# Fewer powers in the last norm, the last residual put into PSUM first, and a new instruction order

### Which function is being tuned?

```python
x = layernorm(x + gat(x, adj))        # attention by exp, three weight products, relu
x = layernorm(x + heads(x, adj))      # 8 heads, tanh of masked scores, relu
x = layernorm(x + weigh(x, adj))      # one softmax weight for each node
h = relu(adj @ (x @ W1) + b1)
h = relu(adj @ (h @ W2) + b2)
x = layernorm(x + adj @ (h @ W3) + b3)

def layernorm(x, eps=1e-05):
    m = mean(x, -1)
    v = var(x, -1)
    return (x - m) / sqrt(v + eps)
```

### What was edited?

It does four things. Lanes 0 to 2 take one power on GpSimd for both graphs in the last norm, and so one aggregation step. In the last lane VectorE writes `x3 + b3` for both graphs into the PSUM places of the last products, which add to it; the identity product and one `c_sum` are gone, and the last lane's W3 products and outputs use places in banks of lanes 0 and 1, with waits for these lanes' sums. Two more filler products stand ahead of the second weight's products. The lists of all engines are put into a new order, of which the parts around the end and around the low parts of the weights are shown.

```diff
-        WARM = 10, 0, 2
+        WARM = 10, 0, 4
+        def s3_at(t, b):
+            return (l1.half(1, 1), l0.half(0, 1))[b] if t is l3 else t.half(b, 1)
+        def out_at(t, b):
+            return (l3, l0)[b].half(0, 0) if t is l3 else t.half(b, 0)
+        def scale_step(n, t, graphs):
+            return t.at(1, graphs[-1] + 1 if n == 3 and t is l3 else 1)
...
 def c_s3(t, b):                                   # TensorE
     pe.wait_ge(h_hi_ready[2], t.at(1))
-    if b == 1:
+    if t is l3:
+        pe.wait_ge(y_ready[3], (l0, l1)[b].at(G, 2 - b))
+    elif b == 1:
         pe.wait_ge(h_ready[2], t.at(1))
-    high_rows(t.half(b, 1), t.h2_hi, b, W_S3, D, True)
+    high_rows(s3_at(t, b), t.h2_hi, b, W_S3, D, True)
...
-def c_x3(t, b):
-    pe.wait_ge(x3b_ready, t.at(1))
-    pe.matmul(t.half(b, 0), ident[:], t.yb[:, b, :], start=False, stop=False, skip_group_check=True)
 def c_out(t, b):
     pe.wait_ge(s_ready[3], t.at(G, b + 1))
-    pe.matmul(t.half(b, 0), t.adj[:, b, :], t.s[:, b, :], start=not t.by_bank(b), stop=True,
+    if t is l3:
+        pe.wait_ge(x3b_ready, t.at(1))
+    pe.matmul(out_at(t, b), t.adj[:, b, :], t.s[:, b, :], start=t is not l3, stop=True,
...
 def c_x3b(t):                                     # VectorE
     dve.wait_ge(b3_loaded, 16)
     dve.wait_ge(x_ready[2], t.at(1))
-    dve.tensor_tensor(t.yb, t.x3, b3_rows[:].unsqueeze(1).broadcast_to([P, G, D]), ALU.add)\
-       .then_inc(x3b_ready, 1)
+    if t is l3:
+        dve.wait_ge(s_ready[2], t.at(1))
+        dve.wait_ge(y_ready[3], l0.at(G, 1))
+        for b in range(G):
+            op = dve.tensor_tensor(out_at(t, b), t.x3[:, b], b3_rows[:], ALU.add)
+    else:
+        op = dve.tensor_tensor(t.yb, t.x3, b3_rows[:].unsqueeze(1).broadcast_to([P, G, D]), ALU.add)
+    op.then_inc(x3b_ready, 1)
...
-            norm_scale(3, l0, [0])                # GpSimd, and so for l1 and l2
-            norm_scale(3, l0, [1])
+            norm_scale(3, l0)
...
             c_s3(l3, 1)                           # TensorE's last steps
-            c_x3(l3, 1)
+            c_s3_lo(l3, 1)
             c_out(l3, 0)
-            c_s3_lo(l3, 1)
             c_out(l3, 1)
...
             norm_stats(1, l1)                     # VectorE, middle
-            norm_aggr(1, l0)
-            lo_of_weights(6)
+            b_x2_lo(l0)
             norm_aggr(1, l1)
-            norm_rows(1, l0)
+            lo_of_weights(5)
             norm_rows(1, l1)
-            lo_of_weights(4)
-            b_x2_lo(l0)
             a_scores(l2, 0)
             a_scores(l3, 0)
+            lo_of_weights(6)
...
             norm_stats(3, l2, [1])                # VectorE's last steps
-            norm_aggr(3, l2, [0])
-            norm_aggr(3, l2, [1])
-            norm_rows(3, l1, [1])
-            c_sum(l3, 0)
+            norm_aggr(3, l2)
             norm_stats(3, l3, [0])
             norm_aggr(3, l3, [0])
+            norm_rows(3, l1, [1])
+            norm_stats(3, l3, [1])
             norm_rows(3, l2, [0])
-            norm_stats(3, l3, [1])
             norm_aggr(3, l3, [1])
             norm_rows(3, l2, [1])
             norm_rows(3, l3, [0])
```

More of the change, by code:

```diff
@@ L793, in _ @@
             a_y2(l1, 1)
-            a_xw1(l1, 0)
             has_consts()
             a_si(l0)
+            a_xw1(l1, 0)
+            a_si(l1)
             has_bias_rows()
@@ L799, in _ @@
             a_xw0(l0, 0)
-            a_si(l1)
-            a_xw0(l1, 0)
+            a_xw1(l1, 1)
             a_ty2(l0, 0)
             a_ty2(l0, 1)
-            a_xw1(l1, 1)
             a_xw0(l0, 1)
+            a_rt(l0)
+            a_xw0(l1, 0)
             a_ty2(l1, 0)
-            a_rt(l0)
             a_ty2(l1, 1)
+            a_tz(l0)
+            a_rt(l1)
+            a_xw0(l1, 1)
             a_y2(l2, 0)
-            a_rt(l1)
-            a_tz(l0)
             a_y2(l2, 1)
-            a_xw0(l1, 1)
             a_tz(l1)
+            a_y2(l3, 0)
+            a_si(l2)
+            a_y2(l3, 1)
             a_xw1(l2, 0)
-            a_y2(l3, 0)
-            a_y2(l3, 1)
-            a_si(l2)
+            a_x1t(l0)
             a_xw1(l2, 1)
-            a_x1t(l0)
             a_xw1(l3, 0)
[L822 to L825, removed]
             has_weights(3)
             a_xpt(l0)
+            a_si(l3)
+            a_xpt_lo(l0)
+            a_x1t(l1)
+            a_ty2(l2, 0)
             a_ty2(l2, 1)
-            a_xpt_lo(l0)
+            a_xp(l0)
             a_xpt(l1)
             a_xpt_lo(l1)
+            a_xw1(l3, 1)
             has_c()
             a_xct(l0)
-            a_xp(l0)
+            a_xct(l1)
             a_xp(l1)
             a_rt(l2)
-            a_xct(l1)
             a_ty2(l3, 0)
@@ L842, in _ @@
             a_xw0(l2, 1)
+            a_rt(l3)
             a_tz(l2)
-            a_rt(l3)
             a_scores(l0, l1, 1)
@@ L848, in _ @@
             a_tz(l3)
+            a_x1t(l2)
             a_xht(l0, 0)
             a_xht(l0, 1)
+            a_xpt(l2)
+            a_xpt_lo(l2)
+            a_xh(l0)
             a_xht(l1, 0)
             a_xht(l1, 1)
-            a_xh(l0)
-            a_x1t(l2)
-            a_xh(l1)
+            a_xp(l2)
             a_x1t(l3)
-            a_xpt(l2)
-            a_xpt_lo(l2)
+            a_xct(l2)
             a_xpt(l3)
             a_xpt_lo(l3)
-            a_xct(l2)
-            a_xp(l2)
+            a_xh(l1)
+            b_x2t(l0)
             a_xp(l3)
             a_xct(l3)
-            b_x2t(l0)
-            a_scores(l2, l3, 0)
             has_weights(4)
             b_qkv(l0, 0)
+            a_scores(l2, l3, 0)
             b_qkv_lo(l0, 0)
@@ L895, in _ @@
             b_qkv_lo(l2, 1)
[L896 to L903, removed]
             has_weights(6)
             c_s2(l0)
+            b_x2t(l3)
+            c_ak(l2)
             c_s2_lo(l0)
+            b_qkv(l3, 0)
+            c_wt(l2)
+            b_qkv_lo(l3, 0)
+            b_qkv(l3, 1)
             c_ax(l1)
+            b_qkv_lo(l3, 1)
             c_h2(l0)
@@ L911, in _ @@
             c_h1_lo(l1)
[L912 to L917, removed]
             has_weights(7)
             c_s3(l0, 1)
+            c_wt(l3)
+            c_s3(l0, 0)
+            c_s3_lo(l0, 0)
+            c_s2(l1)
+            c_ax(l2)
+            c_s2_lo(l1)
+            c_out(l0, 0)
+            c_h1(l2)
             c_h1_lo(l2)
             c_h2(l1)
-            c_s3_lo(l0, 0)
             c_s3_lo(l0, 1)
             c_s2(l2)
-            c_out(l0, 0)
             c_ax(l3)
@@ L938, in _ @@
             c_out(l1, 0)
-            c_s3(l2, 0)
-            c_s3_lo(l2, 0)
+            c_s3(l1, 1)
+            c_s3_lo(l1, 1)
             c_h2(l3)
@@ L1095, in _ @@
             xa_hi(l0, [1])
+            start()
             split_weights(0, 1)
@@ L1106, in _ @@
             a_exp(l0)
-            a_xw1(l0)
-            split_weights(3)
+            xa_hi(l2)
             a_exp(l1)
             xa_hi(l3)
+            split_weights(3)
             a_xw1(l1)
             a_y2(l2)
-            split_weights(5)
             a_y2(l3)
+            split_weights(4)
+            a_x1_hi(l0)
             a_exp(l2)
             a_xw1(l2)
-            split_weights(7)
-            a_x1_hi(l0)
+            a_xpt(l0)
             a_x1_hi(l1)
-            a_xpt(l0)
-            a_xw1(l3)
+            a_xp(l0)
             a_xpt(l1)
             a_exp(l3)
-            a_xp(l0)
+            a_xct(l0)
+            a_xw1(l3)
+            a_xct(l1)
             a_xp(l1)
-            a_xct(l0)
-            a_xct(l1)
             a_tanh(l0, 0)
+            split_weights(6)
             a_tanh(l1, 0)
             a_tanh(l0, 1)
+            a_x1_hi(l2)
             has_biases()
@@ L1133, in _ @@
             a_xht(l0)
+            a_xpt(l2)
+            a_x1_hi(l3)
+            split_weights(5)
+            a_xct(l2)
             a_xht(l1)
[L1135 to L1139, removed]
             a_xpt(l3)
-            a_xct(l2)
             a_xp(l2)
+            b_x2_hi(l0)
             a_xp(l3)
             a_xct(l3)
-            b_x2_hi(l0)
+            b_qk(l0)
+            b_x2_hi(l1)
             a_tanh(l2, 0)
-            b_qk(l0)
             a_tanh(l3, 0)
-            b_x2_hi(l1)
             a_tanh(l2, 1)
@@ L1152, in _ @@
             a_xht(l2)
+            b_qk(l1)
             a_tanh(l3, 1)
-            b_qk(l1)
             a_xht(l3)
+            split_weights(7)
             c_ax_hi(l0)
-            start()
             b_x2_hi(l2)
             c_exp(l1)
+            c_h(l0, 1)
+            c_h_hi(l0, 1)
             b_qk(l2)
             b_x2_hi(l3)
-            c_h(l0, 1)
-            c_h_hi(l0, 1)
+            c_s2(l0)
             c_exp(l2)
-            c_s2(l0)
             b_qk(l3)
@@ L1171, in _ @@
             c_h(l1, 1)
+            c_exp(l3)
+            c_s3(l0, 0)
             c_ax_hi(l2)
-            c_exp(l3)
             c_s2(l1)
@@ L1228, in norm_stats @@
                 for b in graphs:
```

(99 more changed lines are left out.)

76 lines of the change are left out of this document (37 added, 39 removed).

### Where does the old version spend its time?

The page is one execution under the profiler, slowest core; times in us unless marked ns, Lnnn a source line. Parts: engine busy times, 40 slices in busy tenths (PEclk is TensorE's granted clock), DMA queues, the critical chain, the costliest instruction groups (busy, mean ns, idle before and its releaser), DMA issues.

```text
span 110.3 us, 2451 instructions; the slowest of 8 cores (109.0 to 110.3 us)
## 1 busy us (share of the span) xinstructions
PE 101.5 (92%) x922; PEld 93.8 (85%) x922; DVE 85.4 (77%) x232; ACT 63.1 (57%) x143; POOL 16.2 (15%) x38
## 2 busy tenths in 40 slices
PE   7966999999999999999999799999999999999930
PEld 7966999999999897879978668799999999999810
DVE  0502766798884898989897799998999865799991
ACT  2704728240729725669756784458488686887210
POOL 7000000002200000230510002220220020033470
PEclk9999999999999999999999999999999999999995
DMA  3899999700000000000000000000000000002224
GB/s 91 192 243 260 334 299 235 265 5 3 0 6 0 0 0 6 0 3 6 0 0 0 0 6 0 0 3 6 0 0 0 0 0 6 0 0 74 69 92 146
DMA packets 5094, 6.48 MB, mean 59 GB/s; under 512 B 854, under 2 KB 3292, under 8 KB 5084
## 3 DMA queue, kind: packets, MB, share of 16 engines
q1 hardware_dynamic: 4652, 5.95, 19.0%
q10 hardware_dynamic: 432, 0.39, 1.2%
HBM read 5.29 MB, written 1.05 MB: 57 GB/s over the span
## 4 chain that ended last, share of the span: by engine, by line
PE 60%; DVE 20%; DMA 6%; issue 5%; POOL 3%; ACT 2%; SPq 1%; POOLq 1%; DVEq 0%
DMA w_raw<-in_pack 6%; PE ps L453 6%; DVE space L1347 5%; PE ps L411 5%; PE ps L412 4%; PE ps L413 4%; PE ps L432 4%; PE ps L433 4%; POOL rs L1578 3%; DVE stats L1237 3%; PE ps L437 3%; PE ps L534 3%; PE ps L462 3%; PE ps L470 3%; PE ps L464 3%
## 5 line engine op out<-in xcount | busy, mean ns | idle before, releaser
L1578 POOL TENSOR_TENSOR rs<-mv,neg_half 128x2 f32<-128x2 f32 (+1 forms) x20 | 14.2, 716 | 90.8 <-DVE mv L1246 90.8
L411 PE MATMUL ps<-w_hi,split 128*128 128x256 f32 (+1 forms) x48 | 14.9, 311 | 1.8 <-ACT w_hi L981 1.8
L432 PE MATMUL ps<-w_lo,split 128*128 128x256 f32 (+1 forms) x48 | 14.8, 327 | 0.0
L412 PE MATMUL ps<-w_lo,split 128*128 128x256 f32 (+1 forms) x48 | 13.6, 283 | 0.0
L413 PE MATMUL ps<-w_hi,split 128*128 128x256 f32 (+1 forms) x48 | 13.5, 281 | 0.0
L433 PE MATMUL ps<-w_hi,split 128*128 128x256 f32 (+1 forms) x48 | 13.4, 299 | 0.0
L1256 DVE TENSOR_SCALAR space<-space,mv,rs 128x256 f32<-128x256 f32 x31 | 11.3, 403 | 1.7 <-POOL rs L1578 1.5
L1046 ACT ACTIVATE space<-space 128x1024 f32<-128x1024 f32 x8 | 8.5, 1057 | 7.2 <-DVE space L1347 6.9
L1237 DVE BATCH_NORM_STATS2 stats<-space 128x6 f32<-128x256 f32 x31 | 11.8, 417 | 0.4
L991 ACT ACTIVATE space<-ps 128x512 f32<-128x512 f32 x16 | 9.1, 600 | 3.7 <-PE ps L437 2.0
L411 PEld LDWEIGHTS ps<-w_hi,split 128*128 128x128 f32 x48 | 9.2, 192 | 2.0 <-ACT w_hi L981 1.9
(11 more groups left out here) (101 smaller groups left out, 230.6 us busy)
## 6 DMA issues: line engine op xcount, KB each, us to landing
space<-in_pack SPq DMA_DIRECT2D x7, 256.0 KB, 6.7
w_raw<-in_pack SPq DMA_DIRECT2D x5, 256.0 KB, 7.3
out<-space SPq DMA_DIRECT2D x8, 128.0 KB, 1.9
space<-in_pack SPq DMA_DIRECT2D x6, 128.0 KB, 6.4
w_raw<-in_pack ACTq DMA_DIRECT2D x3, 128.0 KB, 3.1
w_raw<-in_pack SPq DMA_DIRECT2D x1, 384.0 KB, 6.7
wv_cols<-in_pack SPq DMA_DIRECT2D x1, 262.5 KB, 6.8
w_raw<-in_pack SPq DMA_DIRECT2D x1, 128.0 KB, 6.5
```

Source lines behind the costliest of these rows:

```text
L411: pe.matmul(dst, left[1], right[0], start=start, stop=False, skip_group_check=True)
L412: pe.matmul(dst, left[0], right[1], start=False, stop=False, skip_group_check=True)
L432: pe.matmul(dst, hi[:, c, b, :], w_low, start=start and c == 0, stop=False, skip_group_check=True)
L1578: pool.tensor_tensor(t.rs[n][:, part], t.mv[n][:, part, 1], neg_half[:, part], ALU.pow)\
```

### What were the times without the change?

| what | value |
|---|---|
| two timed runs | 112.27 and 125.27 us |
| the profiled execution, its own time | 112.12 us |
| its span, slowest core | 110.3 us |
| spans of the 8 cores | 109.0 to 110.3 us |
| TensorE busy | 101.5 us (92%) |
| VectorE busy | 85.4 us (77%) |
| ScalarE busy | 63.1 us (57%) |
| GpSimd busy | 16.2 us (15%) |

### Did it help?

The kernel needs nearly the same time, 0.44% more.

The changed kernel takes 112.44 us (median of 27 runs), the kernel before 112.01 us (median of 26). The ratio of the undisturbed runs is 1.0044, with a 95% interval from 1.0027 to 1.0061: about 0.5 us slower, where 0.8 us faster was forecast. The profiled execution took 112.55 us; its cores span 109.5 to 110.8 us.

The account below looks back on a forecast made before the run. The prediction took TensorE to set the pace over most of the span, with about 4.1 us behind its last product unchanged. 112.2 - 0.9 + 0.2 - 0.1 = 111.4 us, between 109.6 and 112.8 us.

Parts of the forecast that it names:

- TensorE bounds the kernel, and the 4.1 us behind its last product stay as they are: Over most of the span TensorE, 92% busy, sets the pace; order of statistics, power, last rows and store stays, about 4.1 us.
- 0.9 us off TensorE: At the end, the last lane's identity product (0.43 us) and a 0.47 us wait for ScalarE's copy leave TensorE's path.
- VectorE gives back 0.2 us: At the end VectorE loses one sum but writes the residual in two operations; last statistics can queue, costing 0.2 us.
- The two fillers cost nothing: Ahead of the second weight's products, two more fillers fit into the 1.76 us wait behind the old ones: no cost.
- The low parts of the weights move, 0.1 us either way: On the chain ahead of the masked scores, moved low parts change 0.1 us either way; the sum subtracts 0.1 us.
- The merged powers are off the path: In the last norm, the merged powers lie off the path that sets the end; no time was given for them.
- The strongest way to a slower kernel: Low part ahead of lane 1's second-norm rows, last lane's products awaiting sums: TensorE stalls 2 us beyond savings, 113.6 us.

Follow-up runs that it names:

- The one run made for it: Changed kernel without the last lane's residual, one row operation moved ahead, lane 2's W3 products and outputs on TensorE in the old order; 1.0048 of the kernel before.

### Why was the prediction wrong?

The forecast was 111.4 us, 0.8 us faster than the kernel before; measured were 112.44 us against 112.01 us, a ratio of 1.0044 (1.0027 to 1.0061).

**The main cause.** The new order takes back more than the change saves. Counted from the first score product, as means of the 8 cores, there are four parts:

- In the middle of the kernel TensorE comes 0.56 us later to lane 0's first product with W1 (34.00 us, not 33.44 us), with the same steps ahead of it.
- From there to its last product it needs 33.81 us, not 34.62 us. These 0.81 us fit what the change takes off its end: the identity product (0.43 us), and the idle time ahead of the last output (0.47 us, now 0.04 us). So it ends 0.25 us earlier.
- VectorE ends its last rows 2.47 us behind TensorE's last product, not 1.97 us: 0.50 us lost.
- The store behind the last rows ends after 2.56 us, not 2.37 us: 0.19 us lost.

Together that is 0.44 us slower.

The third part comes from the spacing of TensorE's last outputs. Lane 2's last output ends 0.91 us later than before (65.93 us, not 65.02 us), 0.56 us of which come from the middle, and VectorE's sum of that graph waits for it. Behind that sum VectorE works 4.24 us without a gap. Before it was 4.90 us; the residual in PSUM gives most of the difference, as the one sum that the last lane still had is gone (4.30 us with that part alone). 0.91 us later and 0.66 us shorter is 0.25 us later: the last rows end at 70.28 us, not 70.03 us. Four outputs now end within 2.6 us (65.24 to 67.81 us), before within 4.1 us (63.97 to 68.06 us). One graph asks VectorE for a sum, statistics, an aggregation and a row operation, starting 0.34, 0.34, 0.1 to 0.2 and about 0.33 us apart, 1.1 to 1.2 us in all; a graph of the last lane needs no sum now, but its row operation reads PSUM and takes 0.54 us, so it comes to about 1.0 us. Outputs that end 1.4 us apart on average, as before, leave VectorE room for that; outputs 0.9 us apart do not. In the last part, the last five row operations end within 2.0 us instead of 3.3 us on average; in seven variants with the same order the time from the last one to the end of its store was 2.59 to 2.75 us.

What is shown of this: with two row operations behind lane 2's sum shortened by 0.24 us together, the last rows came 0.26 us earlier and TensorE's end did not move. With the last lane's residual left out, 0.67 us of VectorE's work ahead of that sum, the sum started at 66.04 us and the last rows ended at 70.29 us, as in the changed kernel; with a row operation moved ahead as well it was the same. So TensorE's output sets the start of that sum, and VectorE's work behind it the end. With the residual in PSUM put into the kernel before, in its old order, TensorE ended where the changed kernel ends, and the last rows came 0.40 us earlier than in the changed kernel; it took 0.9989 (0.9962 to 1.0016) of the kernel before.

What is not shown: which of the moved steps costs the 0.56 us in the middle. Four of TensorE's steps put back there left it as it was (34.00 us). Nor is it shown that an earlier output of lane 2 alone gives the time back. The one run made for it did not bring the output forward, because ScalarE's copies stood behind its relu operations; and it would give less than 0.91 us, as in the old order with the residual in PSUM the output ended at 65.06 us and VectorE, still at earlier work, took it up at 65.58 us. Nor was the merged power tried apart from the order. That the stores hold each other up rests on 2.41 us with two of them left out; the time of that run, 1.0022 (0.9984 to 1.0060), can't tell.

**Step by step.**

- *TensorE bounds the kernel, and the 4.1 us behind its last product stay as they are.* This is the step that failed. From the last product to the last rows it was 1.97 us before and 2.47 us in the changed kernel, and with the stores 4.34 us became 5.03 us. Nor did the change leave VectorE's order there as it was: its last statistics now start 0.35 us behind the last product, not 0.04 us, and a row operation of lane 2 stands between them and their aggregation. The new order of lane 2's and lane 3's products was in the diff too, and neither it nor the new order in the middle, which costs 0.56 us, had a term of its own.
- *0.9 us off TensorE: the identity product (0.43 us) and the wait for ScalarE's copy (0.47 us).* The size was nearly right: behind lane 0's first W1 product TensorE needs 0.81 us less. But the last product came only 0.25 us earlier, as 0.56 us had been lost ahead of that. In the old order, with the residual in PSUM alone, it came 0.3 us earlier: there TensorE's last low products started 0.54 us later, as VectorE writes the residual ahead of the low part that they wait for.
- *VectorE gives back 0.2 us.* The right place with the wrong size: its last rows went 0.5 us back against TensorE's end. "Busy 6.78 of 7.2 us" should have been read as a limit. The Trainium skill, in Perfetto Trace Analysis, section "Optimization Strategy", says that a kernel can have regimes whose most contended engine changes over time. The traces here agree: in the changed kernel TensorE is busy 9.00 us and VectorE 6.40 us of the 9 us from 90 to 99 us, and 6.69 and 7.00 us of the 7.2 us behind them.
- *The two fillers cost nothing.* On the slowest core the idle time behind them fell from 1.76 to 0.67 us and the next product started at 9.06 us, not at 9.18 us. With two of them taken out again the kernel took 1.0028 (0.9992 to 1.0064) of the kernel before, so a cost of 0.1 or 0.2 us can't be excluded.
- *The low parts of the weights move, 0.1 us either way.* The sum took this as a gain of 0.1 us. One still stands on the chain, now with 0.60 us, before with 0.87 us; no run took these moves alone, so their share in the 0.56 us that TensorE loses in the middle stays open. TensorE's idle time from 60 to 70 us rose from 1.07 to 1.92 us, with two waits of 0.72 us for ScalarE's copy. With four of TensorE's steps there in another order it fell to 1.22 us, but lane 0's first W1 product came no earlier, and the kernel stayed at 1.0048 (1.0018 to 1.0077).
- *The merged powers are off the path.* The power of two graphs takes 1.03 us, that of one about 0.60 us. In the changed kernel no merged power stands on the chain of the end; before, a single one of lane 1 did, with 0.61 us at 100.24 us. The power of the last graph, which is not merged, ends 0.04 us ahead of the last row operation in both kernels. No run took this part alone.
- *The strongest way to a slower kernel* was named as stalls of TensorE by 2 us more than is saved, in the middle and at the last lane's products. In the middle 0.56 us were lost. At the end TensorE idles 0.04 us from 99 us on, against 0.47 us before, so there was no stall at the last lane's products. The loss stayed below what TensorE saves; the kernel came out slower by VectorE's work and the store behind it.

### What carries over to other kernels?

When an engine that seems to set the pace is made faster at the end of a kernel, count for each of its last results what the next engine has to do with it, and compare that with the spacing of these results. Here it is 1.0 to 1.2 us of VectorE's work for each of four outputs, and pulling these outputs together from 4.1 us to 2.6 us moved the queue to VectorE. Find the last place at which the follower still waits for the leader: 0.67 us of work left out ahead of it gave nothing in two runs, and 0.24 us taken out behind it gave 0.26 us.

When a change moves many steps, look for a step that has the same work ahead of it in both kernels, and compare when it starts. Here this splits TensorE's 0.25 us into 0.56 us lost in the middle and 0.81 us gained behind it, which busy totals and idle times did not show.

Count durations from an event behind the loads. The start scattered by over 1 us between cores, but from the first score product on the cores agreed within 0.15 us and the means of like kernels within 0.02 us, so differences of 0.2 us could be read that the times could not tell.

### What did the runs show of the hardware that was not expected?

A row operation on VectorE of 128x8 takes 0.25 and 0.28 us where one of 128x256 takes 0.37 and 0.40 us: 248 columns fewer save 0.12 us of it, so narrowing an operation is a weak way to take it out. One of 128x256 that reads PSUM takes 0.54 us, so the residual in PSUM saves a sum of 0.42 us and gives about 0.14 us of it back in the row operation. The Trainium skill, in Perfetto Trace Analysis, section "Optimizing Scalar/DVE Operations", tells of a data-access overhead for each instruction, about 60 ns for VectorE on SBUF and about twice that in the profiled latency. The trace agrees in kind; what is left at 8 columns, 0.25 us, is above twice 60 ns.

The last store seems to take longer when others are close ahead of it: 2.37 and 2.31 us from the last rows to the end of the span in the two kernels whose last five row operations end within 3.3 and 2.7 us, and 2.56 to 2.75 us in the eight that store all and have them end within 2.0 us, all on the mean of 8 cores in one execution each. Within one execution the cores scatter by 0.8 us (2.22 to 2.99 us in the changed kernel), so this is less firm than the rest.
